# An adaLN transformer block on eight cores: inverse sums used some steps later, loads of rows moved

### Which function is being tuned?

```python
mod = (silu(c) @ wmod).reshape(8, 6, 1, -1)
sa, ca, ga, sb, cb, gb = (mod[:, i] for i in range(6))
ga = (2 * (ga >= 0) - 1) * max(abs(ga), 0.25)          # gb likewise
h = layernorm(x) * (1 + ca) + sa
q, k, v = h @ Wq.T + bq, h @ Wk.T + bk, h @ Wv.T + bv
sim = q @ k.T + relative_bias + causal_mask            # per head
x = x + ga * (softmax(sim) @ v @ Wo.T + bo)
h = layernorm(x) * (1 + cb) + sb
s = 127 / max(abs(h)); h = clip(round(h * s), -128, 127) / s
x = x + gb * (h @ ternary(packed_weight).T * scale + bias)
```

### Which lines change?

The multiplication by the inverse sums comes 2, 6 and 2 steps later in the first three quarters. XL 14 and 15 move from the beginning of the second quarter's work into the feed-forward part of the first quarter. X2 0 and 1 move ahead of the unpacking; X2 2 stays.

```diff
-MULTIPLY = (12, 14, 18, 24)
+MULTIPLY = (14, 20, 20, 24)
...
-           v[20], *_norms(6), *wof[8:10], ("XL", 14), ("XL", 15), v[21], *wof[10:12], v[22], *wof[12:14], mg[7],
-           *wof[14:16], ("BO",), v[23], ("PK", 4), k2[0], ("PK", 5), ("WB", 0), ("PK", 6), k2[1], ("WB", 1), ("PK", 7),
-           k2[2], ("X2", 0), ("X2", 1), ("X2", 2), ("PK", 0), k2[3], ("FB",), ("PK", 1)]
+           v[20], *_norms(6), *wof[8:10], v[21], *wof[10:12], v[22], *wof[12:14], mg[7],
+           *wof[14:16], ("BO",), v[23], ("X2", 0), ("X2", 1), ("PK", 4), k2[0], ("PK", 5), ("WB", 0), ("PK", 6), k2[1], ("WB", 1), ("PK", 7),
+           k2[2], ("X2", 2), ("PK", 0), k2[3], ("FB",), ("PK", 1)]

     rest = _feed_forward(0, [k2[4:6], k2[6:8], q2[6:8]])
+    rest = rest[:5 * PARTS] + [("XL", 14), ("XL", 15)] + rest[5 * PARTS:]
     rest = rest[:PARTS] + [("PK", 2)] + rest[PARTS:2 * PARTS] + [("PK", 3), ("ON",)] + rest[2 * PARTS:]
```

### What does the profiler show before the change?

One profiled execution on the slowest core, in us unless ns is written; L12 is line 12 of the kernel. 1 busy time (PEld: TensorE's weight loads), 2 busy tenths in 40 slices (PEclk: granted clock), 3 DMA queues, 4 the chain that ended last, 5 costly groups with the idle time before them and its releaser, 6 DMA issues.

```text
span 727.4 us, 11742 instructions; the slowest of 8 cores (714.6 to 727.4 us)
## 1 busy us (share of the span) xinstructions
PE 602.4 (83%) x3041; PEld 251.2 (35%) x3041; DVE 346.0 (48%) x717; ACT 423.6 (58%) x516; POOL 101.8 (14%) x215
## 2 busy tenths in 40 slices
PE   1767887798696896889998987898988889998975
PEld 0443333344242332334443332333333333333422
DVE  3212334343135777654462256645332754535686
ACT  2033655455265562556788756666777687887142
POOL 5342013122121001111110001100000000000020
PEclk9999899999898998899999999999999999999998
DMA  8999967849777450234731101324420011211102
GB/s 223 326 221 211 251 187 153 209 124 257 202 124 182 136 114 32 38 71 96 118 96 39 15 16 30 81 81 95 96 51 9 9 39 36 66 39 66 59 30 87
DMA packets 36266, 78.45 MB, mean 108 GB/s; under 512 B 12510, under 2 KB 16510, under 8 KB 34798
## 3 DMA queue, kind: packets, MB, share of 16 engines
q0 software_dynamic: 16240, 51.87, 31.6%
q1 hardware_dynamic: 19966, 25.84, 12.3%
HBM read 82.22 MB, written 10.02 MB: 127 GB/s over the span
## 4 chain that ended last, share of the span: by engine, by line
PE 43%; DMA 21%; ACT 13%; issue 10%; DVE 9%; POOL 2%; SPq 1%; DVEq 1%; ACTq 0%; POOLq 0%
PE p_o L715 11%; PE p_f L633 8%; ACT sP L1167 8%; PE p_s L694 7%; DMA wo_s<-wqk 5%; DMA wmb<-wmb 5%; PE p_f L779 5%; DMA drec<-srec 4%; PE p_f L733 4%; DMA dtau<-staub 3%; PE p_f L647 3%; ACT rows L1180 2%; DVE x L1030 2%; DMA x<-x 2%; PE p_f L662 1%
## 5 line engine op out<-in xcount | busy, mean ns | idle before, releaser
L1167 ACT ACTIVATE sP<-p_s 128x1024 bf16<-128x1024 f32 (+1 forms) x320 | 271.3, 895 | 119.9 <-PE p_s L694 118.4
L715 PE MATMUL p_o<-sP,sV 128*65 128x512 bf16 (+3 forms) x640 | 149.9, 357 | 8.0 <-DVE sP L982 6.8
L982 DVE TENSOR_TENSOR sP<-sP,sE 128x480 bf16<-128x480 bf16 (+2 forms) x152 | 51.4, 359 | 179.5 <-ACT sP L1167 179.2
L694 PE MATMUL p_s<-sQ,sK 64*128 64x512 bf16 (+3 forms) x640 | 95.5, 356 | 19.2 <-ACT sP L1167 17.6
L633 PE MATMUL p_f<-hT,wqk_s 128*128 128x512 bf16 x368 | 92.0, 384 | 6.7 <-DVE x L1030 3.5
L715 PEld LDWEIGHTS p_o<-sP,sV 128*65 128x65 bf16 x640 | 58.0, 111 | 86.8 <-issue 61.6
L647 PE MATMUL p_f<-wv_s,hT 128*128 128x512 bf16 x240 | 60.0, 389 | 11.1 <-DVE b2r L921 4.9
L779 PE MATMUL p_f<-wf_s,qT 128*128 128x512 bf16 x208 | 54.6, 392 | 6.0 <-DVE x L1030 3.3
L733 PE MATMUL p_f<-wo_s,sQ 128*128 128x512 bf16 x213 | 59.3, 402 | 0.0
L694 PEld LDWEIGHTS p_s<-sQ,sK 64*128 64x128 bf16 x640 | 24.9, 94 | 98.5 <-issue 95.9
L990 DVE CAST sQ<-p_o 64x512 bf16<-64x512 f32 x64 | 43.6, 681 | 18.3 <-PE p_o L715 17.1
(11 more groups left out here) (141 smaller groups left out, 612.8 us busy)
## 6 DMA issues: line engine op xcount, KB each, us to landing
wmb<-wmb POOLq DMA_DIRECT2D x32, 512.0 KB, 11.9
wqk_s<-wqk POOLq DMA_DIRECT2D x40, 256.0 KB, 5.8
wma<-wma POOLq DMA_DIRECT2D x8, 1024.0 KB, 21.7
x<-x SPq DMA_DIRECT2D x15, 512.0 KB, 4.9
out<-x SPq DMA_DIRECT2D x15, 512.0 KB, 2.9
sx<-x POOLq DMA_DIRECT2D x10, 512.0 KB, 14.0
srb<-drec SPq DMA_DIRECT2D x31, 128.0 KB
sx_first<-x POOLq DMA_DIRECT2D x6, 512.0 KB, 30.3
```

Of the source, the lines that this page charges most:

```text
L694: m = e.matmul(p_s[s % 2][:, 512 * hb + qoff:512 * (hb + 1)], sK[o:o + 64, kt // 4, d, 128 * (kt % 4):128 * (kt % 4 + 1)], sQ[qc % 2][o:o ...
L715: m = e.matmul(p_o[0:65, 512 * hb + qoff:512 * (hb + 1)], sV[:, kt, 2 * d + hb, :], sP[:, s % 4, hb, qoff:512], start=(kt == 0), stop=(kt ...
L982: e.tensor_mul(sP[:, s % 4, :, lo:lo + width], sP[:, s % 4, :, lo:lo + width], sE[:, 2 * d:2 * d + 2, skip:skip + width]).then_inc(v_p, 1)
L1167: e.activation(sP[:, s % 4, :, qoff:512], p_s[s % 2][:].rearrange("p (h j) -> p h j", h=2)[:, :, qoff:512], AF.Exp, bias=EXPB, scale=F1).t ...
```

### How fast was the old version?

| | |
|---|---|
| time, median of 3 runs | 734.01 us (732.57 to 736.62) |
| profiled execution | 729.51 us, span of its slowest core 727.4 us |
| spans of cores 0 to 7 | 726.0, 715.3, 714.6, 722.9, 720.4, 727.4, 726.6, 721.7 us |
| PE, ACT, DVE, POOL busy, share of the span | 83%, 58%, 48%, 14% |
| chain that ended last, by engine | PE 43%, DMA 21%, ACT 13%, issue 10%, DVE 9% |
| PE busy in 264 to 280 us, core 5 | 10.55 of 16 us |

### Faster or slower?

Change in run time: -0.73%.

The changed kernel takes 725.2 us (median of 20 runs, 720.96 to 748.17) against 730.13 us of the kernel before in the same comparison (20 runs): a ratio of 0.9927, 95% interval 0.9905 to 0.995, or 0.73% faster.

The account below looks back on a forecast made before the run. Transfers, not TensorE's own work, set the pace in the second quarter of attention. 5.3 + 2.3 us for `x` and 6 us for `srb` gave 13.6 us at most, less a quarter about 10 us: 724 us, range 716 to 731 us.

Parts of the forecast that it names:

- The term for the late rows of `x`: Second quarter of attention, projection's first addition: rows issued some 17 us earlier end TensorE's waits of 5.3 + 2.3 us.
- The term for the later multiplication: Second quarter: multiplying six steps later covers VectorE's 11.2 us wait for `srb`, saving most of TensorE's 8.2 us, counted as 6.
- the wait for the sums, 5.2 us, stays: Second quarter: VectorE's 5.2 us wait for `sden` stays; with stalls moving elsewhere, reason to take off a quarter of the gain.
- a move to a quieter place: Second quarter: the 512 KB loads XL 14 and 15 leave a crowded stretch for a quieter one; no gain was given.
- The way to the other side: Second quarter: early loads beside `sden` hold VectorE 5.2 us at two pairs; with crowding, 735 us; chance of slower 0.04.

### Why was the prediction right in the time, and wrong in one of its two terms?

The forecast was 724 us from 734 us, ten less; measured were 725.2 us from 730.13 us, five less, a ratio of 0.9927. The direction and the range held, the gain was half. That 724 and 725.2 us lie so close is partly luck: the kernel before itself came out 4 us lower in the larger comparison, and the range of 716 to 731 us would have held it unchanged.

**The main cause of the gain is that the loads moved, and the larger part seen in the traces belongs to the rows that the projection's first addition reads.** Issued some 16 us earlier, they have landed when VectorE comes to that addition. Before, VectorE stood there up to 7.8 us and TensorE up to 5.3 us behind it. The pair of heads in which this falls took 22.1 us before and 18.7 us after (means of the eight cores; 25.5 and 18.7 us on core 0). The first two pairs of the same quarter, which the move of the other two loads seems to shorten (below), went from 35.0 to 33.0 us. Together that is 5.4 of the 6.0 us by which the mean of the cores fell in these two executions (3.5 us, within 1.9 us, over the later runs of the whole change). With the move of the projection's rows alone the kernel had a ratio of 0.9938 (0.9903 to 0.9973) to the kernel before. With both moves of loads and the multiplication where it was, it took 723.75 us against 723.73 us of the whole change on the same chip: no gain of the later multiplication is seen.

**The term for the late rows of `x` (5.3 + 2.3 us on a slow core) was right in mechanism for its larger part.** On core 0 the 5.3 us are gone and the pair is 25.5 - 18.7 = 6.8 us shorter, some of it from the clock (last section). The 2.3 us were counted wrongly: TensorE still waits 2.1 us there after the change, and before it the cores whose rows were in time waited 2.3 us too. Also wrong was to put a slow core's numbers on the time: in the profiled execution four of the eight cores waited 5 us or more for the rows, the others under 1 us, and the mean of the eight is 3.5 us. The forecast had found support in core 2, which did not wait for `x` and ended at 714.6 us against 726.0 us; but cores 4 and 7 did not wait either and ended at 720.4 and 721.7 us. Other waits, too, decide which core ends last.

**The term for the later multiplication (6 of the 8.2 us that TensorE waited for the probabilities) is the step that failed.** No gain of it was measured: with the multiplication alone put later, the kernel had a ratio of 1.0025 (0.9985 to 1.0065), so at best about 1 us. The wait before it did shrink as forecast, from 6.3 to 1.3 us per core. But VectorE only came earlier to its next instruction that hangs on the same transfer. SyncE issues in order: it stood before the rows of inverses (`srb`) until the 2 KB that they are read from (`drec`) had landed, and only behind them came the transfer of the next sums (`sden`), in that run on core 0 issued 7.3 us after the sums had been written. So VectorE stood before the reciprocal of the sums instead (5.5 to 6.2 us in the mean, 5.2 to 9.0 us on core 0), and before weights (0.1 to 1.1 us). TensorE's standstill moved from 224 to 230 us into 230 to 236 us on core 0, and in the mean of the cores its time without work from 204 to 250 us was 7.2 us before and 7.0 us after. Its waits for VectorE's results grew, for the probabilities from 5.7 to 8.1 us and for the bank emptied into `a2r` from 1.8 to 4.5 us. The forecast had taken "the wait for the sums, 5.2 us, stays" as a small deduction; it was the floor to which the other wait fell. That the order of VectorE's instructions, with the readers of PSUM behind the stall, makes the growth is read from the traces, not isolated by a run; nor was a run made in which `sden` does not stand behind `srb`.

**The two loads of rows for the first norm (the last two of the sequence, 512 KB each) were called only a move to a quieter place, without a price; they seem to be worth something.** Moved alone, they gave 0.9933 (0.9894 to 0.9972); moved back in the changed kernel, they cost 3.2 us, with intervals that overlap, and the first two pairs of the quarter went from 32.9 to 34.5 us. TensorE's time without work from 204 to 250 us was 7.2 us before, 7.0 us with the multiplication alone and 7.1 us with these loads moved back, against 5.9 and 5.5 us in two executions of the whole change, 6.0 us without its multiplication and 6.2 us with these loads alone moved. These are single executions, and with the projection's rows alone moved cores 0 to 3 show 6.3 us against 7.8 us before, so part of such a difference can be chance. The two loads are on GpSimd's queue, while the small transfers that VectorE waits for are on SyncE's. The Trainium skill, "DMA: Bandwidth & Descriptors", section "Issuing engines are not separate DMA queues", says that transfers issued by different engines run on the same 16 DMA engines and interleave; the traces agree in that with these loads alone moved VectorE's wait for `srb`, on the other queue, fell from 6.3 to 3.5 us. How the gain divides between the two moves is open in the times. Alone, on one chip, they give 0.6% and 0.7%; together, on another, 0.5%, and with the later multiplication 0.7% in the first comparison, with intervals of 0.2 to 0.4% to each side. In the mean span of the eight cores, over the runs that the ratios use, the move of the projection's rows alone gives 1.1 us, that of the other two loads 1.3 us, and both 3.2 us, each within some 1.6 to 1.8 us (two standard errors): in this measure neither alone stands clear of noise, and a plain sum is possible.

**The way to the other side was named rightly and was small.** Two early loads beside a small transfer were to hold VectorE before the reciprocal by 5.2 us at two pairs. The wait for the sums is 5.5 us per core before and after, and with only those loads moved it was 6.3 us on cores 0 to 3.

### What carries over to other kernels?

A wait in an engine that works in order is worth what the next wait behind it leaves: before moving one instruction back, look which transfer the next ones depend on, and whether it is issued behind the same one. Where a stretch is paced by transfers, move transfers (start early those that are needed, push out those that are not), not the instructions that wait for them. When a time is set by the slowest of several cores, count a wait by how many of them have it, not by the core that shows it best.

### What did the runs show that was not expected?

A 2 KB transfer (`drec`) could take as long as a large load. The chain of waits of core 0 before, with the start and the length in us:

```profile
212.45 17.45 DMA drec<-srec
231.20 8.28 DMA sden<-rows
...
254.48 5.22 DMA drec<-srec
261.10 12.11 DMA x<-x
```

17.45 us in a stretch in which the DMA engines were busy for half of the time and more (shares of 1.01, 0.78 and 0.50 in the three parts of 212 to 230 us), 5.22 us forty microseconds later. In the changed kernel the transfer of the same place took 13.21 us on that core:

```profile
217.10 13.21 DMA drec<-srec
```

Core 0 before is the worst case. The longest `drec` from 200 to 250 us took 12.8 us in the mean of the cores before and 12.1 us after, so moving XL 14 and 15 away did not cure it. GpSimd had also issued four 512 KB loads of other weights (`wmb`) at 209.91 us; whether they are what slows it was not tested.

Also, the stall for `x` was paid twice. In the 16 us from 264 us TensorE's mean granted clock on core 0 was 0.79 before and 1.00 after the change, where it had 14.57 of the 16 us filled. In smaller slices, before the change:

```profile
270.00:272.00 2.00, 0.00 (x0) 0.00 (x0) 0.00 (x0) 0.00 (x0) 0.00 (x0) 0.91 0.23 75
272.00:278.00 6.00, 3.47 (x11) 1.02 (x12) 4.32 (x9) 0.87 (x2) 0.00 (x0) 0.50 0.06 25
```

TensorE had stood without a matmul for 5.3 us, until 274.24 us, and the clock was 0.50, the lower of its levels of 1.2 and 2.4 GHz, from 272 to 278 us. Four of the projection's matmuls took 1.89 us there; six of them had taken 1.46 us at 267.51 us, at the upper level.
